# Delta mixer: the order of the second flight's output transposes and the first flight's tokens

**Trace summary.** How to read it: one execution, slowest core, us unless ns; L and a number is a source line. 1 busy time by engine, 2 the same in 40 slices (tenths; PEclk the granted TensorE clock), 3 DMA queues, 4 the chain that set the end, 5 groups by cost and what they waited for, 6 DMA issues and landing times. The chain is left out here.

```text
span 4170.2 us, 57354 instructions
## 1 busy us (share of the span) xinstructions
PE 3764.2 (90%) x19926; PEld 2999.4 (72%) x19926; DVE 2165.4 (52%) x4713; ACT 1711.3 (41%) x4129; POOL 498.0 (12%) x344
## 2 busy tenths in 40 slices
PE   4847799999699999999999999999999998699998
PEld 2323478788478878788787887877878877488787
DVE  5547155555354554545545545455454554355554
ACT  3323222322254554544545545445454554322321
POOL 0102200200011010110101101101111110300200
PEclk8979899999799999999999999999999999899999
DMA  2010210311200000000000000000000000301210
GB/s 78 0 40 0 99 53 30 112 40 41 94 1 1 1 22 1 3 20 0 21 2 0 21 2 0 21 2 0 21 2 0 6 21 11 112 31 70 81 51 31
DMA packets 53735, 118.90 MB, mean 29 GB/s; under 512 B 2688, under 2 KB 3840, under 8 KB 52480
## 3 DMA queue, kind: packets, MB, share of 16 engines
q1 hardware_dynamic: 53504, 115.96, 7.8%
HBM read 90.78 MB, written 25.17 MB: 28 GB/s over the span
## 5 line engine op out<-in xcount | busy, mean ns | idle before, releaser
L1408 DVE COPY_PREDICATED b_Tt<-b_new_part,banks 128x256 f32<-128x256 uint8 x384 | 186.2, 485 | 815.6 <-PE banks L1644 815.6
L1587 PE MATMUL banks<-b_x_cur,b_w_cur 128*128 128x256 f32 x2048 | 517.6, 382 | 11.6 <-ACT b_w_cur L1062 10.8
L765 PE MATMUL banks<-f_x_hi,f_w_hi 128*128 128x512 f32 x1024 | 408.0, 398 | 43.2 <-ACT f_silu L634 24.5
L1155 ACT COPY b_em<-banks 128x256 f32<-128x256 f32 x384 | 144.2, 376 | 687.9 <-PE banks L1636 687.9
L1644 PEld LDWEIGHTS banks<-b_Tt,b_em 128*128 128x128 f32 x3072 | 399.1, 191 | 22.0 <-ACT b_em L1155 2.2
L1636 PE MATMUL banks<-b_T,b_At 128*128 128x128 f32 x3072 | 410.5, 277 | 0.5 <-ACT b_T L1149 0.5
L1644 PE MATMUL banks<-b_Tt,b_em 128*128 128x128 f32 x3072 | 405.8, 275 | 1.3 <-ACT b_em L1155 1.0
L765 PE MATMUL banks<-f_x_lo,f_w_hi 128*128 128x512 f32 x1024 | 405.5, 396 | 0.0
L765 PE MATMUL banks<-f_x_hi,f_w_lo 128*128 128x512 f32 x1024 | 405.3, 396 | 0.0
L1587 PEld LDWEIGHTS banks<-b_x_cur,b_w_cur 128*128 128x128 f32 x2048 | 357.2, 192 | 44.6 <-issue 12.1
L1636 PEld LDWEIGHTS banks<-b_T,b_At 128*128 128x128 f32 x3072 | 376.9, 192 | 9.0 <-ACT b_T L1147 6.5
(11 more groups left out here) (241 smaller groups left out, 6371.8 us busy)
## 6 DMA issues: line engine op xcount, KB each, us to landing
f_x_tok<-rows SPq DMA_DIRECT2D x16, 1024.0 KB, 7.4
b_w_load<-in_b_qkvz SPq DMA_DIRECT2D x8, 1536.0 KB, 7.3
f_stage<-in_ffn_gate SPq DMA_DIRECT2D x8, 1024.0 KB, 7.6
f_stage<-in_ffn_up SPq DMA_DIRECT2D x8, 1024.0 KB, 7.5
f_stage<-in_ffn_down SPq DMA_DIRECT2D x8, 1024.0 KB, 4.9
f_x_res<-rows SPq DMA_DIRECT2D x8, 1024.0 KB, 5.6
f_part<-f_x_res SPq DMA_DIRECT2D x8, 1024.0 KB, 4.3
f_x_res<-f_part SPq DMA_DIRECT2D x8, 1024.0 KB, 5.5
```

Of the source, the lines that this page charges most:

```text
L765: mm = pe.matmul(bank, w[:, b, kind, cols], x[:, k, :], start=(k == 0 and i == 0), stop=(k == KD - 1 and i == 2))
L1155: act.copy(half(f.X, i + 1, 0), half(f.wide, i + 1, 0)).then_inc(f.s["X"], 1)
L1408: dve.copy_predicated(half(f.Tt, i + 1, 1), new_part[:, i, :].rearrange("p (a n) -> p a n", n=LEVELS[i + 1]), half(f.right, i + 1, 1)).the ...
L1587: mm = pe.matmul(bank[i][:, 2 * part:2 * part + 2, :], w_cur[:, k, col:col + P], f.x_cur[:, k, :, :], start=(k == 0), stop=(k == KD - 1))
```

**Timings so far.**

- time, median of 3 runs: 4167.89 us (4165.32 to 4171.39)
- the profiled execution: time, span: 4172.12 us, 4170.2 us
- busy: PE, DVE, ACT, POOL: 3764.2, 2165.4, 1711.3, 498.0 us
- mean granted clock of TensorE: 0.966
- projections of outputs (L1689): PE busy: 245.7 us in 512 matmuls

**Task.**

```python
def step(S, xs):
    qt, kt, vt, gt, bt = xs
    S = S * jnp.exp(gt)[..., None, None]
    kv = jnp.einsum('bhk,bhkv->bhv', kt, S)
    delta = (vt - kv) * bt[..., None]
    S = S + jnp.einsum('bhk,bhv->bhkv', kt, delta)
    o = jnp.einsum('bhk,bhkv->bhv', qt * scale, S)
    return (S, o)
_, o = jax.lax.scan(step, S0, xs)
xf = o.astype(jnp.float32) * jax.nn.silu(z.astype(jnp.float32))
var = jnp.mean(xf * xf, -1, keepdims=True)
xn = xf * jax.lax.rsqrt(var + NORM_EPS) * norm_weight
return xn.reshape(B, T, VALUE_DIM) @ w_out.T
```

**Modification.** In two lists, ACT's and PE's, the call of `output_T(B, m - 1)` goes ahead of `tokens(A, m)`. The lists of the other engines and all waits are as they were.

```diff
@@ ACT, pair @@
                 decay(A, m)
-                tokens(A, m)
                 if not first:
                     output_T(B, m - 1)
+                tokens(A, m)
                 silu_qkv(B, m)
                 silu_z(B, m)
                 decay(B, m)
```

**Estimate beforehand.** What ends last at each junction was taken as the bound, DVE's scales in first passes after the change. Eight heads at about 2 us gave 4168 - 16, about 4152 us; with a little less allowed, 4154 us, between 4144 and 4164 us.

**After the run.** New time over old: 0.9911, so faster.

The changed kernel takes 4132.43 us (median of 4 runs, 4129.41 to 4134.86) against 4169.04 us of the kernel before in the same comparison: ratio 0.9911, 95% interval 0.9898 to 0.9923.

A forecast was written before the change was run, and what follows sets the result against it.

The forecast's parts named there:

- At the other junctions I expect almost nothing: Second passes and turns to a new head: DVE sets the pace or waits only 0.51 us, so almost no gain.
- the later key sums: On DVE at the junctions: the sums opening its chain of scales come about 0.7 us later, behind ACT's eviction.
- DVE's wait of 0.51 us: At the turn to a new head: DVE's only wait, which key sums coming 0.7 us later eat up.
- The loop's first passes: First pass of each head's inner loop: projection earlier, PE's clock stays up, about 2 us gained, 16 us over eight heads.
- the forecast's caution: First passes: a little less gain allowed, since ACT's late start may not occur in every head; 4154 instead of 4152 us.
- The way to the other side: All junctions: PE's transposes wait for DVE's output, delaying tokens 0.7 us; 31 x 0.5 us, 4183 us; slower: chance 0.06.

**Why the prediction was wrong.**

Three kinds of junction between pairs are meant here: the loop's first pass of each head, its second pass, and the turn to and start of a new head. Moments are counted from POOL's rsqrt for the second flight's output, the last step ahead of each junction that the change leaves alone, and the interval is the time from one such rsqrt to the next, read from single profiled executions.

**The main cause of the gain.** ACT evicts the second flight's transposed output before it copies the first flight's keys, so PE's projection, and everything in PE's list behind it, comes 0.3 to 1.3 us earlier. That was worth 36.6 us of 4169.0 us, in three ways: the projection, and with it DVE's additions of its result, come earlier in the first passes; TensorE's clock stays up there; and a 128x512 product on POOL, released earlier, no longer stretches a DVE product of that size. The forecast saw the first two. With ACT's two calls swapped alone the kernel took 4129.2 us; with PE's two calls swapped alone 4166.0 us, no difference to the kernel before.

**The step that failed: "At the other junctions I expect almost nothing".** The forecast held that in second passes, turns and starts DVE sets the pace itself, and that at a turn the later key sums eat up DVE's wait of 0.51 us. Up to the additions this was right. At a turn the key sums came 0.58 us later, the wait went, and DVE's second addition began 11.82 us after the rsqrt both before and after. The DVE product behind the additions came 0.33 us earlier at a turn (12.74 against 12.41 us), 0.16 us in a second pass (10.13 against 9.97 us), and no earlier at a start. What the forecast missed sits one step further. The earlier projection lets PE deliver the second flight's decays earlier, ACT's exponential follows, and with it a 128x512 product on POOL. Before, that product ran beside DVE's 128x512 mask product of the first flight and stretched it to 1.53 us at turns; after, it was over in time, and DVE's took 0.69 us. DVE's result is what PE waited for next, 0.71 us at each of these junctions before. The sum of the mask products fell from 66.9 to 50.9 us, so 16.0 us of DVE's time on the path, to be set against a gain of 36.6 us, stood at nothing in the forecast.

The second passes, turns and starts, 22 intervals, gained 14.8 us together where almost nothing was forecast, and the mask product lost 11.2 us in them. A shorter product counts only up to PE's wait for it. Holding POOL's product back by a wait in the kernel before, with nothing else changed, brought the mask product to 0.69 us everywhere (42.9 us in all) and took 0.68 to 0.70 us off each of these intervals, for 0.68 to 0.84 us off the product. The kernel was 27.3 us faster, in the traced execution about 6 us of it by fewer clock falls in the first passes (2 against 5). By these ratios an estimate is that 9 to 10 of the 14.8 us are the mask product, and the rest the earlier work of PE.

**The loop's first passes: the mechanism was right, the total in part by luck.** The forecast had about 2 us a head over eight heads, 16 us; the eight intervals gained 18.5 us. But ACT was late only in heads 1 to 6, as the forecast's caution allowed. These six gained 2.9 us each, about 0.6 us of it in the mask product, and heads 0 and 7 only 0.45 and 0.76 us: a size too low and a count too high made up for each other. In the head that the forecast was read from, the product behind the additions came at 12.00 instead of 14.08 us. PE's idle time was forecast at 1.3 us and measured at 1.42 us; the matmuls took 3.70 us for a forecast 3.7 us; the clock stayed up. Filling PE's wait with repeated work in the kernel before had the same effect on the clock: no slow projection in the first passes, and 77.73 to 76.14 us for those of heads 1 to 6.

**The way to the other side** had PE's transposes waiting for DVE's normalised output. They do wait, 9.6 us in all, and that costs: ACT's part alone is 7.4 us shorter over the intervals than the whole change (3.3 us by the medians). The later key sums did not: the DVE product behind the additions came no later in any kind of junction. It was no rival in size to what ACT's order brings.

**What stays open.** The intervals account for 31.6 of the 36.6 us with the first trace of the kernel before and for 36.2 us with a second one. The two differ by how often the clock fell in the first passes (5 and 6 times, 1.4 to 3.1 us each) and in the last pair (67.2 and 71.6 us), of which 1.7 us are the clock again and the rest is unexplained. Why the clock falls in one execution and not in another after the same wait is open too. How much of the gain is the clock therefore varies between executions, about 9 us by the excess of the slow projections in the first passes.

**What to carry to other kernels.**

When a step moves, follow what it releases on the engines that are not busy: here the miss hung on a POOL product that was not waited for at that moment, but that slowed a DVE product on the path. A group whose mean duration lies above that of the same shape elsewhere (1080 ns against 692 ns) is a cue to look at what POOL does in those moments, and in the changed kernel a plain reordering on POOL was worth as much as a wait. And of two swaps made as one, try each alone: one carried all, the other cost a little.

**What the runs showed of the hardware.**

- DVE and POOL did not share, they took turns. Where POOL's 128x512 product had started ahead of DVE's, POOL's took 1.27 us, as it did alone, and DVE's took its own 0.69 us plus the rest of POOL's, less about 0.14 us: 0.87 us when POOL had started 0.95 us earlier (0.32 us left), 1.53 us when it had started 0.28 us earlier (0.98 us left), in every overlap of over 0.14 us before and after. The Trainium skill (GPSIMD Engine Reference, section 1) says that DVE instructions with two SBUF inputs, or in a mode with two ports, contend with it, and Trainium Architecture — The Big Picture (What this means for kernel authors) calls it an exclusive lock; the traces agree. POOL was held up as well: where a DVE product of SBUF operands was running as it started, its product took 1.46 to 1.63 us in 36 of 38 cases. DVE's products with one operand in PSUM kept 1.12 us for four beside POOL's product, while a DVE product of only 128x4 took 1.23 us beside it instead of 0.16 us (in the changed kernel with POOL's order swapped).
- An outer loop's jump back cost ACT 2.3 to 2.6 us and DVE 2.1 to 2.4 us of idle time, while the inner loop's jump showed none. With ACT's loops alone written out ACT's idle time was gone and DVE's was still 1.1 to 1.4 us; with both written out both were gone, and the kernel was fastest at 4094.8 us.
- PE's clock fell in 17 of 24 waits of 2.5 to 3.2 us in the first passes and in 2 of 5 of 2.3 us in the last pair, in 1 of 12 of 1.5 to 1.9 us, and in none of 24 of 1.0 to 1.6 us. The same wait in the same place did not always do it.
